# A graph-attention kernel with a mixture of experts: the aggregation rounds of a batch of seven chunks issued in one group instead of two

### What is the reference?

```python
def gat_layer(x, src, dst, W, a_src, a_dst, bias, heads, out_ch):
    xW = (x @ W).reshape(n, heads, out_ch)
    e = leaky_relu(alpha_s[src] + alpha_d[dst], SLOPE)
    w = exp(e - segment_max(e, dst)[dst])
    alpha = w / segment_sum(w, dst)[dst]
    out = segment_sum(xW[src] * alpha[:, :, None], dst)
    return out.reshape(n, heads * out_ch) + bias
...
h = elu(gat_layer(layernorm(x), src, dst, W1, a_src1, a_dst1, b1, 4, 64))
x = x + gat_layer(h, src, dst, W2, a_src2, a_dst2, b2, 1, 256)
# mixture, on layernorm(x): e experts, 256 -> 256 -> 256 -> 256
h = relu(bn(einsum('bfd,edh->bfeh', x, W1) + b1))
h = relu(bn(einsum('bfeh,ehk->bfek', h, W2) + b2))
y = einsum('bfeh,ehd->bfed', h, Wo) + bo
x = x + einsum('bfed,fe->bfd', y, softmax(mean(x) @ Wr + br))
```

### Which lines change?

One constant. With it, a batch's rounds are all issued at its last chunk (q = 6, or the unit's last chunk), ahead of the node products of the batch after next, which stay where they are.

```diff
 GATHERS = 4
-CLUSTER = 3
+CLUSTER = 0
 STRIP = 32
```

### Where does the old version spend its time?

How to read it: one execution, slowest core, us unless ns; L and a number is a source line. 1 busy time by engine, 2 the same in 40 slices (tenths; PEclk the granted TensorE clock), 3 DMA queues, 4 the chain that set the end, 5 groups by cost and what they waited for, 6 DMA issues and landing times.

```text
span 2726.0 us, 47819 instructions
## 1 busy us (share of the span) xinstructions
PE 1879.5 (69%) x15209; PEld 1255.2 (46%) x15209; DVE 1532.1 (56%) x3842; ACT 862.2 (32%) x1975; POOL 1734.0 (64%) x1736
## 2 busy tenths in 40 slices
PE   1725454554554545453349999999999999999987
PEld 1412222222222222221127677676677677776777
DVE  6845545555554555552446665665575665656643
ACT  1411111111111111111224454454454454544555
POOL 0057777777777777773777676676676766766300
PEclk9966666766667666665559999999999999999989
DMA  2445555555555555552754444444444444444200
GB/s 73 153 117 141 140 136 139 141 137 138 140 137 140 140 136 139 141 138 77 208 152 124 127 127 121 126 128 117 125 119 127 127 117 124 126 123 124 58 10 11
DMA packets 170043, 335.32 MB, mean 123 GB/s; under 512 B 36710, under 2 KB 115001, under 8 KB 169910
## 3 DMA queue, kind: packets, MB, share of 16 engines
q0 software_dynamic: 82176, 228.89, 32.8%
q1 hardware_dynamic: 86694, 104.38, 12.6%
q10 hardware_dynamic: 1060, 0.86, 0.1%
HBM read 314.20 MB, written 20.64 MB: 123 GB/s over the span
## 4 chain that ended last, share of the span: by engine, by line
PE 37%; DVE 6%; issue 5%; ACT 3%; POOL 1%; DMA 1%; DVEq 1%; ACTq 0%; POOLq 0%
PE ps L2213 27%; PE ps L1082 7%; ACT m_h_hi L2010 2%; POOL m_gathered_rows L853 1%; DVE m_h_lo L2174 1%; ACT m_h_f L2008 1%; PE ps L2253 1%; DMA m_gathered_rows<-node_rows,m_gather_index 1%; PE ps L1061 1%; PE ps L2241 1%; DVE m_stats L2113 1%; DVE m_xr L2104 0%; PE ps L2234 0%; DVE m_xr L2188 0%; DVE m_onehot L981 0%
## 5 line engine op out<-in xcount | busy, mean ns | idle before, releaser
L853 POOL DMA_INDIRECT m_gathered_rows<-node_rows,m_gather_index x856 | 906.3, 1059 | 381.9 <-issue 245.5
L853 POOL DMA_INDIRECT gathered_rows_e<-node_rows,gather_index_e x856 | 823.9, 963 | 267.4 <-issue 235.5
L2008 ACT ACTIVATE m_h_f<-ps,m_bn_t,m_bn_s 128x512 f32<-128x512 f32 (+1 forms) x416 | 313.9, 755 | 602.2 <-PE ps L2213 602.1
L2174 DVE TENSOR_TENSOR m_h_lo<-m_h_f,m_h_hi 128x512 fp32r<-128x512 f32 (+1 forms) x416 | 275.1, 661 | 380.9 <-ACT m_h_hi L2010 380.0
L1082 PE MATMUL ps<-gathered_rows_e,onehot_e 128*32 128x260 f32 x3578 | 351.0, 546 | 81.4 <-DVE gathered_rows_e L963 81.4
L2010 ACT ACTIVATE m_h_hi<-ps,m_bn_t,m_bn_s 128x512 fp32r<-128x512 f32 (+1 forms) x416 | 311.5, 749 | 0.0
L942 DVE TENSOR_TENSOR e_sum_e<-gathered_rows_e,adm_e 128x28 f32<-128x28 f32 (+1 forms) x123 | 23.1, 188 | 455.6 <-DMA gathered_rows_e<-node_rows,gather_index_e 455.5
L1082 PE MATMUL ps<-m_gathered_rows,m_onehot 128*32 128x257 f32 x3578 | 248.3, 408 | 18.4 <-DVE m_onehot L997 18.4
L963 DVE TENSOR_TENSOR gathered_rows_e<-gathered_rows_e,ps 128x1820 f32<-128x1820 f32 (+1 forms) x123 | 249.5, 2029 | 0.3 <-ACT ps L878 0.3
L1082 PEld LDWEIGHTS ps<-gathered_rows_e,onehot_e 128*32 128x32 f32 x3578 | 139.5, 147 | 231.5 <-issue 206.0
L1061 PE MATMUL ps<-table_now_e,onehot_t_e 128*128 128x24 bf16 x1024 | 47.1, 179 | 286.2 <-DVE onehot_t_e L922 279.8
(11 more groups left out here) (234 smaller groups left out, 3078.3 us busy)
## 6 DMA issues: line engine op xcount, KB each, us to landing
place_rows_e<-edge_places SPq DMA_DIRECT2D x123, 224.0 KB
m_place_rows<-edge_places SPq DMA_DIRECT2D x123, 224.0 KB
gathered_rows_e<-node_rows,gather_index_e POOLq DMA_INDIRECT x856
m_gathered_rows<-node_rows,m_gather_index POOLq DMA_INDIRECT x856
node_rows<-acc SPq DMA_DIRECT2D x49, 132.0 KB, 1.9
node_rows<-acc SPq DMA_DIRECT2D x49, 129.0 KB
m_own<-node_rows SPq DMA_DIRECT2D x12, 516.0 KB, 4.4
inp_f<-in_x_dram SPq DMA_DIRECT2D x48, 128.0 KB, 2.1
```

The source lines that it names most:

```text
L853: nc.gpsimd.indirect_dma_start(ring[:, c % RING, :], None, rows_dram, bass.IndirectOffsetOnAxis(idx[:, c // HALF, c % HALF:c % HALF + 1], ...
L2008: nc.scalar.activation(h_f[:, r % 2, 0:T], product, ACT.Relu, bias=shift, scale=scale).then_inc(s_hf, 1)
L2174: nc.vector.tensor_tensor(h_lo[:, m, c, 0:T], h_f[:, r % 2, 0:T], h_hi[:, m, c, 0:T].bitcast(F32), ALU.subtract).then_inc(s_hlo, 1)
```

### How long did it take before?

| | before |
|---|---|
| time, median of 3 runs | 2731.61 us (2728.61 to 2734.67) |
| the profiled execution's own time | 2728.36 us |
| its span in the profile | 2726.0 us |
| mean granted TensorE clock | 0.815 |
| TensorE matmul busy | 1879.5 us (69%) |
| VectorE busy | 1532.1 us (56%) |
| ScalarE busy | 862.2 us (32%) |
| GpSimd busy | 1734.0 us (64%) |

### What happened to the run time?

Slower: a run takes 0.64% more time than it did.

The changed kernel takes 2747.07 us (median of 4 runs, 2743.99 to 2756.3), beside 2730.82 us for the kernel before: a ratio of 1.0064, 95% interval 1.0036 to 1.0092. Measured a second time on another occasion it took 2744.74 us against 2731.22 us, 1.0058 (1.0044 to 1.0072). The profiled execution of the first measurement is the longest of its four, 2756.3 us with a span of 2754.1 us, so its trace shows the loss somewhat too large; the second one's profile, 2741.6 us, is read beside it.

The account below looks back on a forecast made before the run. GpSimd was taken to bound the first layer and TensorE the second; -12 + 18 + 6 + 4 = +16 us gave 2747 us. It predicted 2745 us, 8 times in 10 within 2718 to 2775.

Parts of the forecast that it names:

- The first layer, paced by the gathers, does not change: First layer: GpSimd paces it with 856 gathers of 963 ns each, the ring never full; no change expected.
- The wait grows to about 3.2 us: Second layer, TensorE's wait for the transposed router shares: 1.69 us becomes about 3.2 us, losing 18 us over twelve units.
- The saved switches give 12 us: Second layer, TensorE: entering a cluster takes some 0.16 us; six clusters in twelve units save 12 us, an estimate.
- The low clock behind the wait: Second layer, behind the router-share wait: TensorE runs on at a lower clock, 1.22 us for a pair; no separate term.
- Short waits for VectorE return: Second layer, where a cluster parted an output product from the next hidden one: TensorE waits for VectorE again, 6 us lost.
- Late gathers cost 4 us: Second layer: the ring frees later, so some batches land about when VectorE wants them; 4 us lost.
- the longer clusters would cover later waits of the mixture: Second layer: longer clusters cover later mixture waits, 18 us return, switches stay saved; near 2718 us (faster by over 0.2%: 0.22).

### Why was the prediction right, and where a step missed?

The prediction forecast 2745 us, slower by 0.5%, and 2747.07 us came out. **The main cause of the loss: three rounds of 1.51 us together in each unit's fifth batch, which filled TensorE's wait for the transposed router shares, are moved behind it.** With only these rounds moved, and nothing joined, the kernel took 2752.88 us, 21.7 us more than before; with only these put back in the changed kernel it took 2717.74 us, 29 us less. The wait grew from 1.69 to 3.13 us in eleven of the twelve units. The way and the cause were forecast; that the size fits so well is partly luck, as two terms were off in opposite directions.

Point by point (ten units means ten of the second layer's units in one profiled execution; half clock is the time at a granted clock of 0.50, of which half is counted as lost):

- *The first layer, paced by the gathers, does not change.* Right: the second layer's first gather starts at 1279.29 us after and at 1279.65 us before. TensorE is just under half busy there (548.7 us from 170 to 1279 us before the change), not a little over; nothing hangs on that.
- *The wait grows to about 3.2 us, as its end is set by VectorE, 18 us in twelve units.* Right in mechanism: 3.13 us, 14.4 us in ten units by the trace. The twelfth unit, which waits 2.91 us in both kernels, loses nothing. The chain that ends the wait (ScalarE, then VectorE) starts with the expert product ahead of the cluster, so the cluster was pure filling.
- *The saved switches give 12 us: six clusters in each of twelve units at 0.16 us each.* The term was too small, although only five pairs of clusters are joined in a unit and the sixth cluster just moves. TensorE's busy time without the cost of half clock fell by 17.1 and 15.2 us in ten units in the two profiles of the changed kernel, about 0.3 us for each join. The rows agree: a joined group of 56 passes takes 3.26 us where its parts took 1.51 and 1.96. With four joins kept and the fifth batch put back, the kernel is at 0.9955 (0.9940 to 0.9969) of the one before, so joining is a gain where no wait is uncovered.
- *The low clock behind the wait.* The prediction saw it (1.22 us for a pair of passes) but gave no price to its growing. This is the step that missed, as a term left out. In the unit that was read, the share product took 3.77 us instead of 2.20 and the pairs stayed at 1.05 us for two expert products instead of one. Over ten units half clock rose from 81.9 to 119.2 us in one profile of the changed kernel and to 95.8 in another, a cost of 19 and 7 us. The longer wait alone does not bring this: with only the three rounds moved, or only the fifth batch joined, the wait was 3.13 us too, and half clock was 81.8 and 84.4 us, as before. Why the changed kernel has more of it stays open. The longer half clock and the larger saving of the joins, both missing from the sum, went against each other; that it came out at 2747 us is in part their doing.
- *Short waits for VectorE return where a cluster parted an output product from the next hidden one, 6 us.* Hardly: TensorE's waits for VectorE to add an output to the result (m_xr) rose from 9.3 to 10.6 us in ten units.
- *Late gathers cost 4 us.* The lateness is real, and larger than thought: VectorE waits 70.5 us for gathers in ten units, and waited none there before. Its price is not: with the fifth batch put back VectorE still waited 62.8 us, TensorE's idle time was 3.1 us above before, and the kernel was the faster one. VectorE has the slack.
- *On the other side, the longer clusters would cover later waits of the mixture.* They did not: TensorE's waits for the low parts of the hidden values (m_h_lo) were 34.4 us before and 40.0 and 36.0 after.

The sum over ten units, by the first profile of the changed kernel (23.1 us longer): 14.4 us of uncovered wait, 7 us of other idle time, 18.7 us for half clock, less 17.1 us that the joins save. By the second profile (9.6 us longer): 14.4, 3.5 and 7, less 15.2. The wait is the same in both; half clock is most of what parts them.

Besides the half clock, two points stay open. Joining the fifth batch alone cost 11 us (2739.64 us) where moving its cluster without joining cost 21.7. Over ten units of the profiled executions the two differ by 2.6 us only, about what one join in each unit saves; why the medians differ by more was not found, as the runs of the former spread over 29 us. And about 3 us of other idle time in ten units are there with the fifth batch put back, too; they can come from the late gathers or from the other moved clusters, which were not told apart.

The Trainium skill, in "TensorE: Matmul & The Clock Gate", Part 1, says that the array's clock is gated by how busy it has lately been, between two levels only, and that the number of products at the low one differs between runs of one kernel. The traces here agree: 0.50 and 1.00 in stretches behind the wait, and half clock of 119.2 us in one execution of the changed kernel and 95.8 in another, with the same wait of 3.13 us in each of the ten units.

### What carries over to other kernels?

Before work is grouped to save switches, look at what each piece covers in the order of its engine: a piece just ahead of a wait whose end another engine sets is free, and moving it behind the wait costs nearly its whole length (here 1.44 of 1.51 us in each unit), on TensorE sometimes with more half clock on top. Join the others: four joins in a unit, and one round moved alone, gained 11 us here, and the fifth join lost 29 in their company. A wait that grows on an engine with slack (70 us on VectorE) is no cause until TensorE's idle time shows it.

### What did the runs show of the hardware?

In the kernel before, a wait of 1.69 us on TensorE was followed by half clock in each of ten units (granted clock 0.50 from 1753 to 1756 us in the unit that was read). With the share product put behind one more expert product this wait was 0.83 us, the stretches behind it were at 1.00, and the kernel took 35 us less (2693.91 us): in ten units 9 us less idle time, and half clock down from 81.9 to 37.5 us, worth 22 us by the estimate of half its length.

The length of the wait alone does not settle the clock. In the changed kernel with the share product put behind one more expert product, TensorE waited 2.26 us in each of ten units, longer than 1.69, and went on at 1.00 behind the wait in seven of them. And behind waits of 3.13 us the same share product took from 1.99 to 3.78 us within one execution of the kernel with the fifth batch alone joined. What else the clock follows was not found here.
